# Folding -ln 3 into the text columns of the attention scores with two small bf16 products, and GpSimd's long operations in thirds

### Which function is being tuned?

```python
tokens = jnp.concatenate([q, k, tokens], axis=1)          # q = k = tokens
...
h = jnp.concatenate([h, _L0_txt_ref(x_txt, L0_txt_tables)], axis=1)
...
scores = jnp.einsum('bhid,bhjd->bhij', q, k) * D ** (-0.5)
attn = jax.nn.softmax(scores, axis=-1)
out = jnp.einsum('bhij,bhid->bhjd', attn, v) * gate        # 8 heads of 32
out = out.transpose(0, 2, 1, 3).reshape(B, N, H * D)
return x + out @ W_final.T + b_final
...
_, idx = jax.lax.top_k(weights, k)                         # feed-forward on the chosen half
h = jax.nn.gelu(jnp.einsum('bkd,dh->bkh', sel, w1) + b1)
```

### Which lines change?

ScalarE's exponentials of the text columns now come out divided by 3, as two bf16 products per score tile add -ln 3 to the scores of these columns in PSUM: 128 rows of ones against a constant of 128 rows, of which three hold the bf16 parts of -ln 3 and the others zero, with 44 columns for tiles 0 to 3 and 33 columns for tiles 4 to 6 (each in its own bank). The row sum that ScalarE gives is then the denominator divided by 3, so the text sum and the combination on VectorE go and the reciprocal is taken of that sum. The weights of the values change from 1.5 and 0.5 to 1 and 1/3, and the text rows of the output are multiplied by 3 where the residual is added. Besides, GpSimd's operations over 861 columns in the low part and in the argument of gelu are cut into three of 287 columns, and the counts of tied tokens come out of the comparisons themselves instead of a reduction of their own. GpSimd makes the new constants in the prologue.

```diff
+LOG3_PARTS = (-1.1015625, 0.0029449462890625, 5.27501106262207e-06)
...
+        SHORT = NU // 3
+
         def low_part(eng, k, turn):
 
             eng.wait_ge(hi_ready[k], turn + 1)
-            eng.tensor_tensor(lo[k][:, 0:NU], rest[k][:, :], hi[k][:, 0:NU].bitcast(F32), ALU.subtract).then_inc(lo_ready[k], 1)
+            for a in range(0, NU, SHORT):
+                z = a + SHORT
+                eng.tensor_tensor(lo[k][:, a:z], rest[k][:, a:z], hi[k][:, a:z].bitcast(F32), ALU.subtract).then_inc(lo_ready[k], 1)
...
+            def weightings():
+
+                for n in range(3):
+                    step(pool.affine_select(out=minus_log3[:, :, :], in_=minus_log3[:, :, :], compare_op=ALU.not_equal,
+                                             fill=LOG3_PARTS[n], base=-n, pattern=[[0, T], [0, PT]], channel_multiplier=1))
...
             def gelu_arg(body, c, g):
 
                 Job(body, f"C{3 + g}", c).wait_drained(pool)
-                chain(pool.tensor_tensor(hT[g][:, :], hz[g][:, :], hz[g][:, :], ALU.mult))
-                chain.sync()
...
+                parts = [slice(a, a + SHORT) for a in range(0, NU, SHORT)]
+                for c_ in parts:
+                    chain(pool.tensor_tensor(hT[g][:, c_], hz[g][:, c_], hz[g][:, c_], ALU.mult))
+                chain.sync()
...
-            def text_sums(body, b, s):
+            def reciprocals(body, b, s):
                 if s == STEPS - 1:
 
                     dve.wait_ge(drained[SLOTS - 1], uses_before(body, SLOTS - 1, b))
                 else:
                     Job(body, f"s{s}.{HQ - 1}", b).wait_drained(dve)
-                chain(dve.tensor_reduce(out=s_txt[:, s % 2, :], in_=e[:, s % 2, :, :, PI:P], axis=AX.XY, op=ALU.add))
-
-            def denominators(s):
-
-                r = s % 2
-                chain.sync()
-                chain(dve.scalar_tensor_tensor(out=den[:, r, :], in0=s_all[:, r, :], scalar=1.5, in1=s_txt[:, r, :],
-                                               op0=ALU.mult, op1=ALU.subtract))
-
-            def reciprocals(s):
-                chain.sync()
-                chain(dve.reciprocal(rden[:, s % 2, :], den[:, s % 2, :]))
+                chain(dve.reciprocal(rden[:, s % 2, :], s_all[:, s % 2, :]))
...
-                chain(dve.tensor_scalar(above[:, :], above_cnt[:, :], edge[:, 1:2], None, ALU.is_lt))
-                chain(dve.tensor_scalar(tied[:, :], above_cnt[:, :], edge[:, 1:2], None, ALU.is_equal))
-                chain.sync()
-                dve.tensor_reduce(out=tied_sum[:, :], in_=tied[:, :], axis=AX.X, op=ALU.add).then_inc(tied_ready, 1)
+                chain(dve.tensor_scalar(above[:, :], above_cnt[:, :], edge[:, 1:2], 0.0, ALU.is_lt, ALU.add,
+                                        accum_out=above_sum[:, :]))
+                dve.tensor_scalar(tied[:, :], above_cnt[:, :], edge[:, 1:2], 0.0, ALU.is_equal, ALU.add,
+                                  accum_out=tied_sum[:, :]).then_inc(tied_ready, 1)
...
                         if last is not None:
                             if h == 0:
-                                text_sums(body, b, last)
-                                denominators(last)
+                                reciprocals(body, b, last)
                             if h == 1:
-                                reciprocals(last)
                                 scale_values(last)
...
                 for a, z in pieces(NU + 1):
-                    ins = pe.matmul(j.tile[0:P, a:z], qs[g][:, h, t * P:(t + 1) * P], ks[g][:, h, a:z],
-                                    start=True, stop=True)
+                    pe.matmul(j.tile[0:P, a:z], qs[g][:, h, t * P:(t + 1) * P], ks[g][:, h, a:z], start=True, stop=False)
+
+                for a, z in ((0, 4), (4, T)):
+                    texts = j.tile[0:P, a * P:z * P].rearrange("p (t q) -> p t q", q=P)[:, :, PI:P]
+                    ins = pe.matmul(texts, ones_rows[:, :], minus_log3[:, a:z, :], start=False, stop=True)
                 j.fill(ins)
```

More of the change, by code:

```diff
@@ L132, in build @@
         copies = sb("copies", [128, 1], BF16)
+        out_weight = sb("out_weight", [128, 1])
+        ones_rows = sb("ones_rows", [128, P], BF16)
+        minus_log3 = sb("minus_log3", [128, T, PT], BF16)
         zeros7 = sb("zeros7", [128, T])
@@ L202, in build @@
         s_all = sb("s_all", [P, 2, HQ])
-        s_txt = sb("s_txt", [P, 2, HQ])
-        den = sb("den", [P, 2, HQ])
         rden = sb("rden", [P, 2, HQ])
@@ L227, in build @@
         tied_sum = sb("tied_sum", [P, 1])
+        above_sum = sb("above_sum", [P, 1])
         tie_no = sb("tie_no", [P, T])
@@ L247, in build @@
         patch_weights_in = sem("patch_weights_in")
+        weighting_ready = sem("weighting_ready")
         token_weights_scaled = sem("token_weights_scaled")
@@ L403, in place_first @@
             for h in heads:
-                for part, ready, rows_ in ((hi, hi_ready, ROWS_OF[name][0]), (lo, lo_ready, ROWS_OF[name][1])):
-                    eng.wait_ge(ready[name], 1)
+                for part, ready, n, rows_ in ((hi, hi_ready, 1, ROWS_OF[name][0]), (lo, lo_ready, NU // SHORT, ROWS_OF[name][1])):
+                    eng.wait_ge(ready[name], n)
                     place(eng, 0, name, h, part, rows_)
@@ L470, in place_quad @@
             def place_quad(g, turn):
-                for n, (part, ready) in enumerate(((hi, hi_ready), (lo, lo_ready))):
+                for n, (part, ready, parts) in enumerate(((hi, hi_ready, 1), (lo, lo_ready, NU // SHORT))):
                     for name in "qk":
-                        sp.wait_ge(ready[name], turn + 1)
+                        sp.wait_ge(ready[name], parts * (turn + 1))
                         for h in range(HQ):
@@ L544, in late_consts @@
                 step(pool.memset(images[:, :], 1.0))
-                step(pool.memset(v_weight[:, :], 1.5))
+                step(pool.memset(v_weight[:, :], 1.0))
                 step(pool.memset(copies[:, :], 3.0))
+                step(pool.memset(out_weight[:, :], 1.0))
+                step(pool.memset(ones_rows[:, :], 1.0))
+                step(pool.memset(minus_log3[:, :, :], 0.0))
                 step(pool.memset(zeros7[:, :], 0.0))
@@ L551, in late_consts @@
                                          base=PI, pattern=[[0, P]], channel_multiplier=-1))
-                step(pool.affine_select(out=v_weight[:, :], in_=v_weight[:, :], compare_op=ALU.is_gt, fill=0.5,
+                step(pool.affine_select(out=v_weight[:, :], in_=v_weight[:, :], compare_op=ALU.is_gt, fill=1.0 / 3.0,
                                          base=PI, pattern=[[0, 1]], channel_multiplier=-1))
@@ L556, in late_consts @@
                 pool.memset(ys[:, :, :], 0.0).then_inc(consts_ready, 1)
+            def weightings():
+                for n in range(3):
+                    step(pool.affine_select(out=minus_log3[:, :, :], in_=minus_log3[:, :, :], compare_op=ALU.not_equal,
+                                             fill=LOG3_PARTS[n], base=-n, pattern=[[0, T], [0, PT]], channel_multiplier=1))
+                pool.affine_select(out=out_weight[:, :], in_=out_weight[:, :], compare_op=ALU.is_gt, fill=3.0,
+                                   base=PI, pattern=[[0, 1]], channel_multiplier=-1).then_inc(weighting_ready, 1)
             def gather(b, sizes):
@@ L667, in gelu_arg @@
                 Job(body, f"C{3 + g}", c).wait_drained(pool)
-                chain(pool.tensor_tensor(hT[g][:, :], hz[g][:, :], hz[g][:, :], ALU.mult))
+                parts = [slice(a, a + SHORT) for a in range(0, NU, SHORT)]
+                for c_ in parts:
+                    chain(pool.tensor_tensor(hT[g][:, c_], hz[g][:, c_], hz[g][:, c_], ALU.mult))
                 chain.sync()
-                chain(pool.tensor_scalar(hT[g][:, :], hT[g][:, :], 0.044715, 1.0, ALU.mult, ALU.add))
+                for c_ in parts:
+                    chain(pool.tensor_scalar(hT[g][:, c_], hT[g][:, c_], 0.044715, 1.0, ALU.mult, ALU.add))
                 chain.sync()
-                pool.tensor_tensor(hT[g][:, :], hT[g][:, :], hz[g][:, :], ALU.mult).then_inc(gelu_arg_ready, 1)
+                for c_ in parts[:-1]:
+                    chain(pool.tensor_tensor(hT[g][:, c_], hT[g][:, c_], hz[g][:, c_], ALU.mult))
+                chain.sync()
+                c_ = parts[-1]
+                pool.tensor_tensor(hT[g][:, c_], hT[g][:, c_], hz[g][:, c_], ALU.mult).then_inc(gelu_arg_ready, 1)
             def find_edge(b):
@@ L701, in prologue @@
                 late_consts()
+                weightings()
                 first_rstd("y", PI)
@@ L897, in gelu_z @@
                 j.wait_filled(act)
-                act.wait_ge(lo_ready["qk"[g]], turn)
+                act.wait_ge(lo_ready["qk"[g]], NU // SHORT * turn)
                 j.drain(copy(hz[g][:, :], j.tile[:, 0:NU]))
@@ L1138, in add_residual @@
                 wait(dve, base_ready, START + b)
```

(11 more changed lines are left out.)

### What does the profiler show before the change?

How to read it: one execution, slowest core, us unless ns; L and a number is a source line. 1 busy time by engine, 2 the same in 40 slices (tenths; PEclk the granted TensorE clock), 3 DMA queues, 4 the chain that set the end, 5 groups by cost and what they waited for, 6 DMA issues and landing times.

```text
span 1126.4 us, 18687 instructions
## 1 busy us (share of the span) xinstructions
PE 941.6 (84%) x5964; PEld 548.6 (49%) x5964; DVE 829.2 (74%) x1844; ACT 688.8 (61%) x1272; POOL 529.3 (47%) x535
## 2 busy tenths in 40 slices
PE   3578889889898898989889898989898998898764
PEld 2354445545554454545544455545555455445342
DVE  6326877887868967887878977787868877878724
ACT  3346587757766675657756685657756585666510
POOL 4555442861387408861377407861277605440230
PEclk9557899979989998979989897989979898999855
DMA  2135214220353023421253023320354023420000
GB/s 51 28 91 132 64 43 113 70 65 21 70 125 93 0 63 86 110 48 27 70 130 80 0 63 83 102 60 11 69 127 96 5 63 74 103 64 1 23 1 22
DMA packets 65082, 71.71 MB, mean 64 GB/s; under 512 B 44075, under 2 KB 48664, under 8 KB 65048
## 3 DMA queue, kind: packets, MB, share of 16 engines
q1 hardware_dynamic: 58340, 67.05, 24.9%
q0 software_dynamic: 4896, 3.05, 1.7%
q10 hardware_dynamic: 1812, 1.18, 0.5%
HBM read 9.65 MB, written 4.97 MB: 13 GB/s over the span
## 4 chain that ended last, share of the span: by engine, by line
PE 44%; DVE 28%; issue 12%; ACT 9%; POOL 5%; SPq 1%; DMA 1%; DVEq 0%; ACTq 0%; POOLq 0%
DVE negmax L1097 15%; PE o_acc L1620 11%; PE slot L1602 10%; PE slot L1499 8%; PE slot L1492 6%; ACT e_flat L892 5%; PE o_acc L1609 3%; PE slot L1486 3%; POOL rows_flat L572 2%; PE slot L1655 2%; DVE s_txt L1108 2%; ACT pn_flat L827 2%; DVE hi_q L1164 2%; SPq L396 1%; DVE tied L1181 1%
## 5 line engine op out<-in xcount | busy, mean ns | idle before, releaser
L892 ACT ACTIVATE e_flat<-slot,negmax 123x861 f32<-123x861 f32 x448 | 437.7, 978 | 305.7 <-DVE negmax L1097 303.6
L1097 DVE TENSOR_REDUCE negmax<-slot 123x1 f32<-123x861 f32 x448 | 466.1, 1048 | 169.9 <-PE slot L1602 165.3
L1602 PE MATMUL slot<-ks,qs 128*123 128x512 f32 (+1 forms) x896 | 315.4, 436 | 58.8 <-ACT e_flat L892 53.3
L1602 PEld LDWEIGHTS slot<-ks,qs 128*123 128x123 f32 x896 | 145.1, 199 | 176.4 <-ACT e_flat L892 92.0
L1620 PE MATMUL o_acc<-e_flat,vs 123*32 123x349 f32 (+1 forms) x1792 | 212.4, 596 | 7.0 <-DVE vs L1124 6.5
L572 POOL DMA_INDIRECT rows_flat<-in_L_txt_tables,ids_now x153 | 152.5, 997 | 60.2 <-issue 48.2
L1609 PE MATMUL o_acc<-blank 128*128 128x162 bf16 x1140 | 155.1, 248 | 0.0
L678 POOL PARTITION_ALL_REDUCE edge<-edge x8 | 3.1, 389 | 261.8 <-issue 261.8
L1609 PEld LDWEIGHTS o_acc<-blank 128*128 128x128 bf16 x1140 | 74.8, 103 | 84.1 <-issue 84.1
L1620 PEld LDWEIGHTS o_acc<-e_flat,vs 123*32 123x32 f32 x1792 | 50.9, 118 | 110.4 <-issue 93.0
L892 ACT ACTIVATION_READ_ACCUMULATOR e_flat<-slot,negmax 123x1 f32 x448 | 87.4, 195 | 0.0
(11 more groups left out here) (231 smaller groups left out, 1363.9 us busy)
## 6 DMA issues: line engine op xcount, KB each, us to landing
qs<-hi_q SPq DMA_DIRECT2D x128, 107.6 KB
qs<-lo_q SPq DMA_DIRECT2D x128, 107.6 KB
ks<-hi_k SPq DMA_DIRECT2D x124, 107.6 KB
ks<-lo_k SPq DMA_DIRECT2D x124, 107.6 KB
patches<-in_x SPq DMA_DIRECT2D x114, 49.0 KB
out<-o_c SPq DMA_DIRECT2D x16, 196.0 KB
rows_flat<-in_L_txt_tables,ids_now POOLq DMA_INDIRECT x153
out<-o_c SPq DMA_DIRECT2D x8, 215.2 KB
```

The costliest lines, as they stand in the source:

```text
L892: j.drain(act.activation(e[:, s % 2, h, :, :], j.tile[0:P, 0:NU].rearrange("p (t q) -> p t q", t=T), ACT.Exp, bias=negmax[:, s % 2, h:h + ...
L1097: dve.tensor_reduce(out=negmax[:, s % 2, h:h + 1], in_=j.tile[0:P, 0:NU], axis=AX.X, op=ALU.max, negate=True).then_inc(negmax_ready, 1)
L1602: ins = pe.matmul(j.tile[0:P, a:z], qs[g][:, h, t * P:(t + 1) * P], ks[g][:, h, a:z], start=True, stop=True)
```

### How long did it take before?

| what | before |
|---|---|
| device time, median of 3 runs | 1127.18 us (1125.48 to 1132.68) |
| the profiled execution | 1127.88 us, span 1126.4 us |
| mean granted clock of TensorE | 0.869 |
| TensorE matmul busy | 941.6 us, 84% |
| VectorE busy | 829.2 us, 74% |
| ScalarE busy | 688.8 us, 61% |
| GpSimd busy | 529.3 us, 47% |

### What happened to the run time?

Run time went down by 3.0%.

The changed kernel took 1089.2 us (median of 4 runs, 1086.88 to 1097.67) against 1126.33 us before (median of 4 runs); the ratio is 0.9695, 95% interval 0.9655 to 0.9736, so about 34 us are gone by the ratio and 37 by the medians. The profiled execution took 1088.15 us, with a span of 1086.0 us. Now and then an execution runs in a slower state; here that is a single one, the 1096.11 us of the run with the products left out, which counts in its median and its profile but not in its ratio.

The account below looks back on a forecast made before the run. TensorE (44% of the chain) and VectorE (28%) were taken to bound the kernel by turns. The terms summed as 1127 - 33 - 5 + 22 = 1111 us, with 1088 to 1138 us in 8 cases of 10.

Parts of the forecast that it names:

- VectorE's removed sums and combinations: Text-column sum and combination in 112 steps on VectorE: 94.4 us busy, 35% taken as on the path, 33 us gained.
- GpSimd's thirds: GpSimd's operations in thirds hold VectorE's scaling of the values less long: some 5 us gained.
- the new products on TensorE: Two small products on each of 448 score tiles: 0.11 us per tile, 50 us, 44% counts, 22 us lost.
- the counts of tied tokens fused: Fused counting on VectorE: about 1 us, cancelling against the constants GpSimd makes in the prologue.

### Why the forecast had the right side and less than half the size

The forecast was 1111 us, 16 us less than before: 33 us gained by VectorE's removed sums and combinations, 5 us by GpSimd's thirds, 22 us lost by the new products on TensorE. The kernel took 1089.2 us against 1126.33, just inside the forecast's range of 1088 to 1138 us, with more than twice the gain.

**The main cause is VectorE's relief.** With it alone, the products left out and GpSimd's operations whole, the kernel took 1091.56 us, a ratio of 0.9702 (0.9648 to 0.9757) to the kernel before, 33 us less. The whole change has 0.9695. The forecast took 94.4 us of busy time off VectorE, put 35% of it on the path and so came to 33 us as well, but that the two agree so well is partly luck. The interval alone allows 27 to 40 us, and this kernel also has the counts of tied tokens fused, which the forecast held to weigh about 1 us and to cancel against the new constants, though "tied" has 1% of the chain before, about 11 us. Of the chain before, added piece by piece, 30 us are sums and combinations, and 18 us are the comparisons and the reduction of the counts; with the relief alone those 18 us are down to 0.3. In the kernel before they stood like this on the chain of one image (start us, us, what):

```profile
426.22 0.81 DVE above L1180
427.03 1.97 DVE tied L1181
```

How the 33 us divide between the sums and combinations and the fused counts was not measured.

**The step that failed is the term of the thirds, and with it that of the products.** The forecast had the thirds give 5 us and the products cost 22, 17 us lost together. The runs show that they cancel: the whole change has 0.9695 and the relief alone 0.9702. The thirds were too small wherever they were measured. By themselves on the kernel before they took 21 us (1107.11 us, ratio 0.9812), and taken out of the changed kernel they cost 14 (1105.45 us, ratio 0.9822 against 0.9695). The forecast suspected that the combination was held, but as the change removes it, its 5 us were for the scaled values alone. Shortest, median and longest in ns over the kernel before show that the combination and the comparisons were held as well:

```profile
L1114 DVE SCALAR_TENSOR_TENSOR den<-s_all,s_txt x112: 161/164/2005, 95.3 to 1063.0; 123x4 f32<-123x4 f32 x112
...
L1124 DVE TENSOR_TENSOR vs<-v,rden x112: 291/293/1818, 97.9 to 1063.9; 123x128 f32<-123x128 f32 x112
...
L1164 DVE TENSOR_SCALAR hi_q<-route,w_tok x16: 654/660/2420, 239.4 to 1096.2; 123x861 bf16<-123x861 f32 x16
```

With 42.2 us busy the combination was held 42.2 - 112 x 0.161 = 24 us, with 46.3 us the scaled values 46.3 - 112 x 0.291 = 14 us, and with 21.0 us the comparisons of hi_q 21.0 - 16 x 0.654 = 11 us; the comparisons of the counts add 15 us (18.6 us busy, 16 of about 0.22 in their shortest case). Thirds give back only part of that, and not where the forecast looked. On the kernel before VectorE was busy 18.3 us less with them, and the scaled values not at all (46.3 and 47.2 us). In the changed kernel it was 15.5 us, and 14 of these were the scaled values (57.8 us with whole operations, 43.7 with thirds), because without the combination they are what meets GpSimd's long operations.

The share was wrong too. The forecast gives none for its 5 us, but the held time was worth about its full length: 21 us of time for 18.3 us of busy time in one case and 14 for 15.5 in the other, against 33 for 83.9 with the relief. It lies mostly in two places, one of them beside the argument of gelu, where from 490 to 500 us VectorE is busy 9.79 of 10 us. With thirds there alone about 14 of the 21 us came back (1111.22 us, ratio 0.9877), with an interval of 7 to 21 us. The other place is the end of the image, where the comparisons of the counts run beside the low part. Thirds in both places brought those for tied tokens from 12.7 to 5.5 us, thirds beside gelu alone left them at 11.8, and in the changed kernel the fused ones are not held at all (1.7 us with whole operations and with thirds). That would explain 21 us of thirds before and 14 after, but the intervals are too wide to show it.

**The products were priced too high for the changed kernel.** 0.11 us per score tile was the estimate, 0.08 us the measurement on the chain, 36 us in all in place of 50. Added to the kernel before they cost 20 us (1149.08 us, ratio 1.0179), close to the forecast's 22. Taken out of the changed kernel they gave 12 (1083.93 us, ratio 0.9591 against 0.9695), and put on top of the relief alone they cost 13. The difference between 20 and 12, 0.7% of the time, is no larger than what the intervals of these three ratios leave room for, so nothing is read from it.

**The parts, added.** Relief 0.9702, products on top 0.9822 / 0.9702 = 1.012, thirds on top 0.9695 / 0.9822 = 0.987: -33, +13, -14 us, together -34. The forecast had -33, +22, -5. The last two terms are off by 9 us each in this order; put on the kernel before one at a time, they are +20 and -21. Each step between two runs is uncertain by 7 us or so, so the sizes of these two are rough, while it is not in doubt that the relief is the largest.

**The clock is not a cause of its own.** The profiled executions show a mean granted clock of 0.869 before and 0.93 after, which invites the story that the small products keep TensorE from pausing. With the products left out the kernel was faster, not slower, and with the products alone (constant zero, nothing else changed) it was slower, so they don't earn their time by the clock. In the stretch beside the argument of gelu the clock did fall to its lower level twice before the change (0.50 from 490 to 493 and from 497 to 507 us) and not once after it. The first fall followed 1.19 us in which TensorE was idle to 487.67 us, before the first of VectorE's held operations there began at 488.20; only the second, after 1.44 us idle to 496.89, stands behind VectorE's 2.99 us on the comparisons of hi_q. That part of the thirds' gain comes by way of the clock is possible by these rows, but no run here separates it. Other executions of the kernel before had clocks of 0.866 to 0.908 at times within 0.7% of one another, so the mean clock is a poor guide by itself.

**Where the rest of VectorE's relief went.** 83.9 us less on VectorE gave 33 us, and what took the place of the rest is open. In the changed kernel the chain goes over GpSimd for 20% (5% before), at the end of an image over its maximum across partitions, the two additions behind it, the low parts, and then its gathers, the largest item with 7%. But that is no measure of what the relief lost: with the thirds alone and no relief GpSimd has 19% of the chain, and with the relief and the products but whole operations 9%. The wait of TensorE's matmuls for the placement of the low parts, in us, times and the longest, is this in the kernel before:

```profile
PE slot L1602 <- DMA ks<-lo_k: 3.0, 2, 2.5
```

and this in the changed kernel:

```profile
PE slot L1616 <- DMA ks<-lo_k: 10.7, 5, 3.7
```

It grew, but it was 8.2 us with the relief alone and 2.0 us with relief and products, so it too does not follow the relief. How much a shorter chain on GpSimd would give was not tried.

### What carries over to other kernels?

An operation whose mean is far above its median is probably being held, not working: 377 against 164 ns here. Sum busy time minus count times the shortest case over all of an engine's groups and look in the timeline at what runs beside the long ones. That sum is the most there is to gain, not the gain: of some 63 us of such time the thirds gave back 18.3. What did come back counted about in full, as much of it lay in a stage where this engine was the limit, and not by the engine's average share. When an operation that was held is taken away, look for the next one to be held in its place: here the scaled values went from 46.3 to 58.3 us. And give every part of a change its own term and its own run, also one that seems to weigh nothing: the fused counts, put at about 1 us, had 18 us of the chain before, and are now inside the 33 us of the relief, which agree with the forecast only as a whole.

### What did the runs show of the hardware that was not expected?

Two bf16 products of 44 and 33 columns, each with a weight load of 128 x 123 that lasts 141 ns, take 40 ns each on TensorE's chain when they stand behind larger products (0.08 us for both at a granted clock of 1.00, and 0.13 to 0.14 us at 0.50, from 428 to 431 us of the changed kernel).

A comparison that also writes its sum is not held where the plain one is. The kernel before compares 123 x 7 elements beside GpSimd's low part, VectorE's timeline first, then GpSimd's:

```profile
426.94 2.05 DVE L1181 TENSOR_SCALAR tied<-above_cnt,edge 123x7 f32<-123x7 f32 x1
```

```profile
426.96 2.01 POOL L364 TENSOR_TENSOR lo_q<-rest_q,hi_q 128x861 f32<-128x861 f32 x1
```

That is so in the six of eight images where the low part runs beside it, 2.04 to 2.05 us; in the other two it takes 0.22. With the relief alone and the same whole low part the fused comparison begins at 419.00 us, 0.01 us behind GpSimd's low part of 2.02 us, and takes 0.22; none of its 8 is above 0.218. The small operations that follow it are held instead (the scan of tie_no up to 1.90 us).

Cutting GpSimd's work does not always let VectorE in. With the thirds alone the longest scaled values took 2.10 us, with whole operations 1.82. In the changed kernel a VectorE product with two inputs in SBUF (0.955 us in its shortest case) began at 481.24 and took 2.35 us, so it was held for 1.4 us while GpSimd worked through three thirds of 0.68 us each. VectorE's timeline, and GpSimd's beside it:

```profile
481.24 2.35 DVE L1102 SCALAR_TENSOR_TENSOR x2T<-x2T,zT 64x784 f32<-64x784 f32 x1
```

```profile
480.83 1.93 POOL L689 TENSOR_TENSOR pn_flat<-rest_q 128x287 f32<-128x287 f32 x3
482.85 2.92 POOL L692 TENSOR_SCALAR pn_flat<-pn_flat 128x287 f32<-128x287 f32 x3
```

2.35 - 0.955 = 1.4 us puts the start of its work at 482.64, behind two borders between thirds. GpSimd's side grew too: its next three thirds took 2.92 us together, where the whole operation had taken 0.93 us at the same place before.
